# Counting graph edges with one packed product per 128 edges instead of two

### What is the reference?

```python
adj = zeros((N, N)); adj = adj.at[row, col].set(1.0); adj = adj.at[col, row].set(1.0)
adj = adj + eye(N)
adj = adj / maximum(adj.sum(axis=1, keepdims=True), 1.0)
out = diffusion_weights[0] * h                  # h = layernorm(x) @ W + b
cur = h
for i in range(3):
    cur = adj @ cur
    out = out + diffusion_weights[i + 1] * cur
# beside it: linear attention (q, k, v, out), then a mixture of experts; layer 2 has
# graph attention, whose softmax over edges weighs a pair of nodes by its number of edges
```

### Which lines change?

The value of a source node is cut into its lower seven bits and its half. The source one-hot has 128 columns in place of 256, and its entry is 1 for the lower half and -4096 for the upper half, which takes a second operation and a second per-row scalar (`radix`) in the same instruction. One product of 128 source columns by 256 target columns takes the place of two. The sum of a group of 32 columns holds both counts in one number; two groups lie in the two halves of bank 2. VectorE then takes the numbers apart by a copy to integers, a shift, two arithmetic operations and two additions of the groups. The matrix comes out as source by target, so `countT` is made first and `count` is what is transposed; the two copies of the counts on ScalarE are gone.

```diff
+    FIELD_BITS = 12
+    FIELD = float(1 << FIELD_BITS)
...
-        onehot = ring[:, :].bitcast(bf16).rearrange("p (j a n) -> p j a n", j=RING, a=2)
+        onehot = ring[:, 0:RING * 192].bitcast(bf16).rearrange("p (j n) -> p j n", j=RING)
...
+        sums_i = hr[:, 0, :].bitcast(i32).rearrange("p (g n) -> p g n", g=2)
...
-            sp.wait_ge(count_full, 1)
+            sp.wait_ge(sums_full, 1)
             sp.dma_start(w1t, A["w1t"]).then_inc(w1t_in, 16)
...
-            for t in range(T):
-                act.wait_ge(count_full, 1)
-                copy(count[:, t, :], half(2 + t, 0)).then_inc(count_ready, 1)
             yT_part(0, (4, 5))
             act.wait_ge(linked_ready, 2)
-            copy(countT[:, :, :], bank[7][:, :].rearrange("p (c n) -> p c n", c=T)).then_inc(countT_ready, 1)
+            copy(count[:, :, :], bank[7][:, :].rearrange("p (c n) -> p c n", c=T)).then_inc(count_ready, 1)
...
+            go(V.tensor_scalar(radix[:, :], edges[:, 0, :], float(P), None, ALU.is_ge))
+            settle()
+            go(V.scalar_tensor_tensor(edges[:, 0, :], radix[:, :], -float(P), edges[:, 0, :], ALU.mult, ALU.add))
+            go(V.tensor_scalar(radix[:, :], radix[:, :], -FIELD - 1.0, 1.0, ALU.mult, ALU.add))
+            settle()
 
             def onehots(j0, j1):
                 for j in range(j0, j1):
                     if j >= RING:
                         dve.wait_ge(onehot_used, j - RING + 1)
-                    for a in range(2):
-                        ins = V.tensor_scalar(onehot[:, j % RING, a, :], iota_bf[:, :], edges[:, a, j:j + 1], None,
-                                              ALU.is_equal)
-                    ins.then_inc(onehot_ready, 1)
+                    V.tensor_scalar(onehot[:, j % RING, 0:P], iota_bf[:, 0:P], edges[:, 0, j:j + 1], radix[:, j:j + 1],
+                                    ALU.is_equal, ALU.mult)
+                    V.tensor_scalar(onehot[:, j % RING, P:P + N], iota_bf[:, :], edges[:, 1, j:j + 1], None,
+                                    ALU.is_equal).then_inc(onehot_ready, 1)
...
             context(6)
 
-            dve.wait_ge(count_ready, 2)
-            go(V.tensor_scalar(far[:, :, :], count[:, :, :], 1.0, None, ALU.min))
-            settle()
-            dve.wait_ge(countT_full, 1)
+            def counts():
+
+                sums = bank[2][:, :].rearrange("p (g n) -> p g n", g=2)
+                dve.wait_ge(sums_full, 1)
+                go(V.tensor_copy(sums_i, sums))
+                settle()
+                go(V.tensor_scalar(sums_i, sums_i, FIELD_BITS, None, ALU.arith_shift_right))
+                settle()
+                go(V.tensor_scalar(count[:, :, :], sums_i, -1.0, 0.0, ALU.mult, ALU.max))
+                settle()
+                go(V.scalar_tensor_tensor(far[:, :, :], count[:, :, :], FIELD, sums, ALU.mult, ALU.add))
+                V.tensor_tensor(countT[:, 1, :], count[:, 0, :], count[:, 1, :], ALU.add).then_inc(countT_ready, 1)
+                settle()
+                V.tensor_tensor(countT[:, 0, :], far[:, 0, :], far[:, 1, :], ALU.add).then_inc(countT_ready, 1)
+
+            counts()
+            dve.wait_ge(countT_ready, 2)
+            go(V.tensor_scalar(far[:, :, :], countT[:, :, :], 1.0, None, ALU.min))
+            settle()
+            dve.wait_ge(count_full, 1)
...
             def counts(j0, j1):
                 for j in range(j0, j1):
                     pe.wait_ge(onehot_ready, j + 1)
-                    for t in range(T):
-                        ins = mm(half(COUNTB[t], 0), onehot[:, j % RING, 1, t * P:(t + 1) * P],
-                                 onehot[:, j % RING, 0, :], start=j == 0, stop=j == ET - 1)
+                    ins = mm(half(2, j // GROUP), onehot[:, j % RING, 0:P], onehot[:, j % RING, P:P + N],
+                             start=j % GROUP == 0, stop=j % GROUP == GROUP - 1)
                     if j < ET - 1:
                         ins.then_inc(onehot_used, 1)
                 return ins
 
-            COUNTB = (2, 3)
+            GROUP = int(FIELD) // P
...
             yT_made(0, (4, 5))
-            pe.wait_ge(count_ready, 2)
-            for s in range(T):
-                for t in range(T):
-                    ins = nc.tensor.transpose(bank[7][:, s * N + t * P:s * N + (t + 1) * P],
-                                              count[:, t, s * P:(s + 1) * P], ident[:, :])
-            ins.then_inc(countT_full, 1)
+            pe.wait_ge(countT_ready, 2)
+            for t in range(T):
+                for s in range(T):
+                    ins = nc.tensor.transpose(bank[7][:, t * N + s * P:t * N + (s + 1) * P],
+                                              countT[:, s, t * P:(t + 1) * P], ident[:, :])
+            ins.then_inc(count_full, 1)
```

More of the change, by code:

```diff
@@ L108, in gps_two_layers @@
         edges = sb("edges", [P, 2, ET])
+        radix = sb("radix", [P, ET])
         xa = sb("xa", [P, T, D])
@@ L198, in gps_two_layers @@
         onehot_used = sem("onehot_used")
-        onehot_ready, count_full, count_ready, countT_full, linked_ready, countT_ready = (sem(n) for n in
-            ["onehot_ready", "count_full", "count_ready", "countT_full", "linked_ready", "countT_ready"])
+        onehot_ready, sums_full, countT_ready, count_full, linked_ready, count_ready = (sem(n) for n in
+            ["onehot_ready", "sums_full", "countT_ready", "count_full", "linked_ready", "count_ready"])
         h_full, hr_ready, cur_rounded, cur_ready, step_full, step_read = (sem(n) for n in
@@ L874, in _ @@
             gate_hidden(0, (4, 5, 7, 6))
-            dve.wait_ge(countT_ready, 1)
+            dve.wait_ge(count_ready, 1)
             for t in range(T):
@@ L1271, in _ @@
             context(6)
-            counts(48, 64).then_inc(count_full, 1)
+            counts(48, 64).then_inc(sums_full, 1)
             pe.wait_ge(ctx_ready, 2)
```

### Where does the old version spend its time?

The page is one execution under the profiler, slowest core; times in us unless marked ns, Lnnn a source line. Parts: engine busy times, 40 slices in busy tenths (PEclk is TensorE's granted clock), DMA queues, the critical chain, the costliest instruction groups (busy, mean ns, idle before and its releaser), DMA issues.

```text
span 239.6 us, 2687 instructions
## 1 busy us (share of the span) xinstructions
PE 213.2 (89%) x932; PEld 138.3 (58%) x932; DVE 139.9 (58%) x432; ACT 51.6 (22%) x118; POOL 21.3 (9%) x36
## 2 busy tenths in 40 slices
PE   0699999999999589999949999999979997399994
PEld 0585647598579538874416586468744542238541
DVE  2896689995579715142253719797924684615302
ACT  2003021233301011210000219930642302003200
POOL 3940100000010200000022000000200010100000
PEclk9999999999999559999999999999999999559869
DMA  6999994002999000008150000000000000000002
GB/s 159 365 386 292 313 403 167 0 3 82 360 419 369 0 0 0 0 3 304 46 175 0 1 3 1 0 0 3 0 0 0 3 0 0 1 0 0 0 0 88
DMA packets 8668, 23.64 MB, mean 99 GB/s; under 512 B 2376, under 2 KB 2376, under 8 KB 8400
## 3 DMA queue, kind: packets, MB, share of 16 engines
q1 hardware_dynamic: 8656, 23.48, 27.3%
HBM read 22.95 MB, written 0.52 MB: 98 GB/s over the span
## 4 chain that ended last, share of the span: by engine, by line
PE 58%; DVE 7%; issue 1%; POOL 1%; ACT 0%; DVEq 0%
PE bank L1076 10%; PE bank L1206 10%; PE bank L1194 9%; PE bank L1102 7%; PE bank L1113 3%; PE bank L1151 3%; PE bank L1157 3%; PE bank L1090 2%; PE bank L1158 2%; DVE xT L586 1%; DVE stats L565 1%; PE bank L1142 1%; PE bank L1394 1%; PE bank L1364 1%; PE bank L1391 1%
## 5 line engine op out<-in xcount | busy, mean ns | idle before, releaser
L1102 PE MATMUL bank<-raw,xT 128*128 128x512 f32 x88 | 39.1, 594 | 0.0
L773 DVE TENSOR_SCALAR ring<-iota_bf,edges 128x256 bf16<-128x256 bf16 x128 | 27.0, 299 | 5.7 <-PE bank L1250 5.6
L1102 PEld LDWEIGHTS bank<-raw,xT 128*128 128x128 f32 x88 | 16.4, 190 | 18.9 <-issue 18.7
L303 POOL TENSOR_TENSOR rstd<-veps,minus_half 128x1 f32<-128x1 f32 x14 | 8.7, 632 | 170.3 <-DVE veps L573 88.9
L1206 PE MATMUL bank<-raw,ring 128*128 128x512 f32 x48 | 23.8, 657 | 0.0
L1090 PE MATMUL bank<-ident,xn 128*128 128x128 f32 x40 | 8.1, 366 | 17.5 <-DVE xn L578 17.5
L1194 PE MATMUL bank<-xT,raw 128*128 128x256 f32 x96 | 23.4, 393 | 0.0
L1194 PEld LDWEIGHTS bank<-xT,raw 128*128 128x128 f32 x96 | 17.8, 193 | 3.8 <-issue 1.6
L1090 PEld LDWEIGHTS bank<-ident,xn 128*128 128x128 f32 x40 | 6.5, 191 | 19.3 <-issue 9.8
L1206 PEld LDWEIGHTS bank<-raw,ring 128*128 128x128 f32 x48 | 10.1, 213 | 12.9 <-issue 12.8
L1113 PE MATMUL bank<-xT,raw 128*128 128x256 f32 x64 | 16.5, 417 | 0.8 <-issue 0.8
(11 more groups left out here) (239 smaller groups left out, 316.2 us busy)
## 6 DMA issues: line engine op xcount, KB each, us to landing
raw<-in_up SPq DMA_DIRECT2D x6, 512.0 KB, 8.8
raw<-in_down SPq DMA_DIRECT2D x6, 512.0 KB, 12.2
raw<-in_k SPq DMA_DIRECT2D x4, 512.0 KB, 8.8
raw<-in_q SPq DMA_DIRECT2D x4, 512.0 KB, 9.7
raw<-in_v SPq DMA_DIRECT2D x4, 512.0 KB, 11.4
raw<-in_out SPq DMA_DIRECT2D x4, 512.0 KB, 7.6
raw<-in_gat SPq DMA_DIRECT2D x4, 512.0 KB, 6.7
raw<-in_gnn SPq DMA_DIRECT2D x2, 512.0 KB, 10.3
```

Source lines behind the costliest of these rows:

```text
L303: nc.gpsimd.tensor_tensor(rstd[:, t:t + 1], veps[:, t:t + 1], minus_half[:, t:t + 1], ALU.pow)\
L773: ins = V.tensor_scalar(onehot[:, j % RING, a, :], iota_bf[:, :], edges[:, a, j:j + 1], None, ALU.is_equal)
L1102: ins = mm(bank[banks[t]][:, :], xT_at(c, t), w.at(c), start=c == 0, stop=c == C - 1)
```

### How long did it take before?

| what | value |
|---|---|
| median of 3 runs | 241.29 us (240.7 to 241.75) |
| profiled execution, own time | 241.34 us |
| its span | 239.6 us |
| TensorE matmul (PE) busy | 213.2 us, 89% |
| TensorE weight load (PEld) busy | 138.3 us, 58% |
| VectorE (DVE) busy | 139.9 us, 58% |
| ScalarE (ACT) busy | 51.6 us, 22% |
| mean granted TensorE clock | 0.942 of full speed |

### What was predicted before the run?

VectorE and TensorE were taken as nearly full around the change, VectorE leading, with the first output projection's start reaching the end. Its 0.4 us delay plus 0.3 us for a possible clock fall gave 242.0 us, range 239.4 to 244.4.

### Faster or slower?

Slower: a run takes 0.69% more time than it did.

The changed kernel takes 242.78 us, median of 42 runs (241.12 to 248.99), against 241.07 us (238.28 to 244.71) for the kernel before beside it. The ratio of the compared runs is 1.0069, 95% interval 1.0044 to 1.0093: slower by 0.7%, about 1.7 us.

What follows compares the result with a forecast made beforehand.

Steps and rivals of the forecast that it cites:

- VectorE, not TensorE, sets the pace of the counts: Count stage: VectorE leads, so halving TensorE's products (1.83 of 3.66 us per block) ends little more than VectorE's 1.48 us pause.
- The halved one-hot does not get shorter: VectorE's one-hots: halved width saves 0.03 to 0.06 us, second scalar costs about 0.065; 6.65 us per block instead of 6.36.
- The decoding takes 3.1 us on VectorE: Behind the context on VectorE: six added decoding operations take about 3.1 us, so the counts are apart near 59.1 us.
- the projection behind the counts starts 0.4 us later: First output projection on TensorE: after 0.6 us of transposes it starts near 59.9 instead of 59.55 us, +0.4 us.
- my sum: VectorE's one-hots: three blocks lose 0.9 us, the pause returns 1.4; the last ends near 52.9 instead of 53.4 us.
- A fall of the clock, with a third of a chance, adds 0.3 us: TensorE's new idle times before context and transposes: a clock fall may cost up to 3 us; 0.3 us added to the point.
- The case for a faster kernel, one-hots done at 49.6 us: VectorE's one-hots: if the second scalar is free and the halved instruction saves 0.065 us, the kernel takes 239.0 us.
- The sum: Whole kernel: projection start +0.4 us and clock allowance 0.3 us; predicted 242.0 us, range 239.4 to 244.4.
- the three ways: Outcomes for the whole kernel: faster with chance 0.2, within half a per cent 0.44, slower 0.36.
- a fall in the idle time at 80 us: Kernel before: where TensorE idled at 80 and 203 us, the profile's windows show its granted clock at 0.5.

### Why the prediction met the time and missed the mechanism

The main cause of the measured 0.7%, as far as the runs show it, is TensorE's clock. Halving the count products makes TensorE run out of work: it ends the last block almost together with VectorE's last one-hot and then waits 2.71 us for the context. In that gap its granted clock falls to 0.5 (for 3.4 us in the traced execution of 242.85 us), and the next product takes 3.38 us, where it takes 1.99 at full clock. With the gap filled by 22 products of constants the clock stayed at 1.0 and the kernel took 241.0 us (240.05 to 241.48). Beside it the changed kernel took 242.18 to 242.81 us in the three runs there from which the ratio is taken, and 241.1 to 243.2 us in all such runs.

- *VectorE, not TensorE, sets the pace of the counts, so the halved products give back little more than a pause of 1.4 us.* Right in kind, too small in size. With half of the products left out of the kernel before, 7.2 us less of TensorE, the projection behind the counts started 0.57 us earlier, but with the clock at half behind a gap like this one. With that gap filled and the clock at 1.0 it started 2.37 us earlier. So TensorE did hold the stage up by about 2.4 us, and VectorE keeps the rest of the 7.2.
- *The halved one-hot does not get shorter, because its second per-row scalar costs what the columns save.* Right in kind: 304 ns for 128 columns with two scalars, 277 for 256 with one. Without the second operation and its scalar it took 248 ns. I had put the scalar at 0.065 us (0.056 measured) and the halved width at 0.03 to 0.06 (0.031). A block of 16 columns lost more than I counted: from its first one-hot to the next operation the last block takes 6.71 us (46.74 to 53.45), before 6.27 (47.07 to 53.34), so 0.44 us and not 0.29. The Trainium skill, page "VectorE: DVE Perf Modes", section on the TRN2 errata, says that operations that read from SBUF run slower than their specification by a fixed cost per instruction and not by a factor. The trace fits that, as half the columns took off only 31 of 279 ns.
- *The decoding takes 3.1 us on VectorE.* Right: 3.0 us.
- *So the projection behind the counts starts 0.4 us later.* This step failed in sign. At full clock it starts 0.30 us earlier (33.71 us behind the first count product against 34.01). The last one-hot came about 0.2 us earlier than in my sum, and I let transposes and start of the projection take 0.8 us where at full clock they took 0.50: the copies for the projection, which the kernel before waits for, were made by then.
- *A fall of the clock, with a third of a chance, adds 0.3 us.* This is the mis-sized term. The clock fell there in all three traces of the changed kernel that left the gap empty. In the traced execution of 242.85 us the output projection started 34.35 us behind the first count product, 0.64 us later than with the gap filled (33.71), which is less than the 1.4 us that the slow product took more, since TensorE would have waited about 1.05 us for the decoding anyway.
- *The case for a faster kernel, one-hots done at 49.6 us.* By its own terms (0.065 us for each of 48 columns, and the pause of 1.4) the last one-hot would end 4.5 us earlier, at 48.9 us.
- *The sum.* I forecast +0.7 us and it was about +1.7. The 242.0 us with a range of 239.4 to 244.4 held, but of the three ways the largest chance, 0.44, stood on a change within half a per cent, and it came out slower by 0.7%, which had 0.36. That the time lay so near owes something to luck: the path was priced 0.7 us too long and the clock too low, and the two errors partly cancelled. At equal mean clock (0.942 or 0.943) the two kernels take 241.67 and 241.43 us, so by that comparison the work itself, moved from TensorE to VectorE, comes out even. The kernel before had 21 of 32 runs at a mean clock of 0.950 or 0.957; the changed one had none of 61, and its runs in the ratio are at 0.943 to 0.935.

What stays open is how the 1.7 us come about from start to end. The traces of the two kernels (spans 239.6 and 241.0 us) do not show it. The changed kernel's is 0.75 us behind already at its first count product, after projections that took 9.68 us in place of 9.04 and that range from 8.77 to 9.68 over the traces of all variants. It is 0.34 us further behind when the output projection starts and hardly more until 207 us. From there on the clock is at half for 13.7 us (206.2 to 219.8) in place of 10.2 (204.8 to 215.0), and then for 3.4 us in place of 6.8, which gives most of it back. Behind the output projection both traces are at half clock for the same 28 us in sum, so their mean clocks, 0.942 and 0.935, differ by the fall in the gap alone. Why the later falls shift was not shown. Filling the gap does not control them: with half of the products left out of the kernel before and its gap filled, the projection started 1.8 us earlier than without the filling, and yet only one run of four (238.18 us) was faster than the 239.04 to 241.51 us without the filling; in the traced one of 244.76 us the clock fell at 122.9 and 133.1 us instead. Whether the filled kernel is still slower than the one before (ratio 1.0040, 0.9993 to 1.0086) is not settled either.

### What carries over to other kernels?

Work taken off an engine that is always busy buys little (2.4 of 7.2 us here) if another engine, almost as busy, hands it the data: ask which engine's last instruction releases the stage, and price the change there, second scalars and fixed costs included. If the relieved engine is TensorE, look at what it will do in the time it gains: a gap of 2.7 us before a dense stage cost it half its clock here, and a few idle products in the gap are a cheap test of that. And where a kernel's runs fall into groups, list time against mean granted clock before explaining a difference of a per cent.

### What did the runs show of the hardware that was not expected?

- The length of an idle gap, 2.7 us, is not enough to tell whether the clock falls. In all three traces of the changed kernel it fell within the gap before the context, after the last 16 count products had come spread over 3.40 us instead of 1.91. With half of the products left out of the kernel before they came within 2.97 us, and it fell 0.1 us behind the gap. Without the second scalar they came within 2.33 us, and behind the same gap of 2.71 us the clock stayed at 1.00. These are five traces in which other short waits of TensorE differ too, so they show an order and no rule. Before the second layer TensorE waits 2.69 us in every kernel here: behind that gap the clock stayed at 1.0 in the kernel before, in the changed kernel's execution of 242.85 us and in the changed kernel with its gap filled, and it fell in the other five traces, at 122.9 to 126.4 us.
- The clock fell without idleness too. In the kernel before it fell at 78.5 us, while TensorE still ran products of two columns back to back (L1076, until 79.9 us); the prediction counted this as a fall in the idle time at 80 us. The window from 78 to 79 us shows TensorE busy throughout and a granted clock of 0.75 on average, the ones before it 1.00.
- The Trainium skill, page "TensorE: Matmul & The Clock Gate", section "Part 1: The HAM clock gate", says that the number of slow products at a kernel's start varies from run to run of the same kernel. Here the start ran at full clock, but the falls later on vary in the same way: the mean granted clock of the kernel before takes the values 0.957, 0.950, 0.942 and once 0.928, and its time goes from 238.2 to 244.6 us with them.
- The recorded length of a VectorE instruction is not its pace. In the first profile of the changed kernel the 128-wide one-hots of the last three blocks are recorded with 333 ns on average, in its other executions with 304 or 305, and yet in both a 128-wide one starts 0.20 us after a 256-wide one, and that one 0.22 us after a 128-wide one.
